# Dealing the projections of later heads to the attention steps by another measure, in a low-rank transformer block on eight cores

### Which function is being tuned?

```python
x = x + 0.5 * ffn(layernorm(x))          # ffn: sigmoid(xr @ Wr.T) * (relu(xk @ Wk.T)**2 @ Wv.T), token-shift mixes xr, xk
x = x + attn_block(layernorm(x))
x = x + 0.5 * ffn(layernorm(x))

# attn_block, 16 heads of 64, causal, S = 2048; projections of rank 48, output of rank 768, MLP of rank 512
x1 = layernorm(h)
Q, K, V = x1 @ q_U @ q_V + q_b, x1 @ k_U @ k_V + k_b, x1 @ v_U @ v_V + v_b   # per head
ctx = softmax(causal(Q @ K.T / 8)) @ V
h = h + ctx @ out_U @ out_V + out_b
h = h + gelu(layernorm(h) @ fc1_U @ fc1_V + fc1_b) @ fc2_U @ fc2_V + fc2_b
```

### What was edited?

The measure by which `fill` deals units to the steps is another. Before, a step's budget was a table value (4, 3.5 or 2) times a scale. Now it is an estimate in TensorE columns: `ratio` times the step's exponentials, less the step's own attention products; a step with few exponentials gets less than before relative to a full one. The ratio is 1.3 up to pair 3 and 1.2 in pairs 4 to 6 (in the old measure a full step there had 6 units of 512 columns up to step 87, then 5.4; now some 5.8, then 5.1). The merges, which could all be dealt from step 104 on, get start and due steps of their own: `A` one every two steps from step 94 to 116, `ob` at 118, `bo` at 120 and 125, `fb` at 126, each due four steps later. The 12 `W` units, dealt in the first 14 steps of the last pair at 6.4 pieces a step, may now be dealt to its 19 first steps at a ratio of 1.12. The instructions themselves are the same.

```diff
-    def weight(u):
-        return {"V": 0.75, "Wq": 1.5, "A": 1.5, "ob": 6, "bo": 6, "fb": 12}.get(u[0], 1)
-    def room(g):
+    def cost(u):
+        return {"V": 384, "Wq": 512, "A": 512, "ob": 2400, "bo": 3072, "fb": 3200}.get(u[0], 512) + 6.0
+    def room(g, ratio):
         j = [j for j in range(NB) if g % STEPS >= j * (j + 1)][-1]
         n = g % STEPS - j * (j + 1)
-        return 4.0 if n < 2 * j else 3.5 if n == 2 * j else 2.0
-    def fill(jobs, first, last, scale):
+        cols = 1024 if n < 2 * j else 896 if n == 2 * j else 384
+        return ratio * (4 * cols + 210.0) - (2 * cols + 500.0)
+    def fill(jobs, first, last, ratio):
         jobs, left, cur, i = list(jobs), 0.0, None, 0
         for g in range(first, last + 1):
-            left += scale(g) * room(g)
+            left += room(g, ratio(g))
...
-                n = min(matmuls(cur) - i, max(1, round(left / weight(cur))))
+                n = min(matmuls(cur) - i, max(1, round(left / cost(cur))))
                 slots[g].append((cur, i, i + n))
                 i += n
-                left -= n * weight(cur)
+                left -= n * cost(cur)
...
-    fill([(0, 1, u) for u in block_units(1)], 0, 1, lambda g: 8.0)
-    fill([(2, 5, u) for u in block_units(2)], 2, 5, lambda g: 3.2)
-    fill([(6, 11, u) for u in block_units(3)], 6, 11, lambda g: 2.1)
+    fill([(0, 1, u) for u in block_units(1)], 0, 1, lambda g: 5.0)
+    fill([(2, 5, u) for u in block_units(2)], 2, 5, lambda g: 2.3)
+    fill([(6, 11, u) for u in block_units(3)], 6, 11, lambda g: 1.65)
...
-    jobs += [(STEPS * 5 + 4, STEPS * 7 - 1, u) for i, u in enumerate(merge)]
-    fill(jobs, 11, STEPS * 7 - 1, lambda g: 1.5 if g < 88 else 1.35)
-    fill([(STEPS * 7, STEPS * 7 + 13, ("W", hc, h)) for hc in range(6) for h in range(2)],
-         STEPS * 7, STEPS * 7 + 13, lambda g: 1.6)
+    since = {"A": STEPS * 4 + 14, "ob": STEPS * 5 + 18, "bo": STEPS * 6, "fb": STEPS * 6 + 6}
+    for i, u in enumerate(merge):
+        g = since[u[0]] + (2 * i if u[0] == "A" else 5 * u[1] if u[0] == "bo" else 0)
+        jobs.append((g, g + 4, u))
+    fill(jobs, 11, STEPS * 7 - 1, lambda g: 1.3 if g < STEPS * 4 else 1.2)
+    fill([(STEPS * 7, STEPS * 8 - 2, ("W", hc, h)) for hc in range(6) for h in range(2)],
+         STEPS * 7, STEPS * 8 - 2, lambda g: 1.12)
```

### Where does the old version spend its time?

One profiled execution on the slowest core, in us unless ns is written; L12 is line 12 of the kernel. 1 busy time (PEld: TensorE's weight loads), 2 busy tenths in 40 slices (PEclk: granted clock), 3 DMA queues, 4 the chain that ended last, 5 costly groups with the idle time before them and its releaser, 6 DMA issues.

```text
span 1068.6 us, 16930 instructions; the slowest of 8 cores (1064.0 to 1068.6 us)
## 1 busy us (share of the span) xinstructions
PE 1016.2 (95%) x6278; PEld 459.5 (43%) x6278; DVE 549.5 (51%) x1013; ACT 537.0 (50%) x646; POOL 187.5 (18%) x185
## 2 busy tenths in 40 slices
PE   3999999999999999898998999999999999999998
PEld 1444444454444444344343444444444444444443
DVE  6568979654646546566368980012120433734523
ACT  2335354267777787876775454333333354341321
POOL 2021423400000001110022137670000000023030
PEclk9999999999999999999999999999999999999999
DMA  9982377642110116750087899952300026041212
GB/s 167 209 220 69 90 142 164 121 100 69 31 27 17 28 28 98 110 81 9 8 207 213 112 123 154 211 96 48 63 16 1 1 40 115 5 119 79 40 79 79
DMA packets 94686, 95.89 MB, mean 90 GB/s; under 512 B 67856, under 2 KB 75152, under 8 KB 93328
## 3 DMA queue, kind: packets, MB, share of 16 engines
q0 software_dynamic: 20112, 52.74, 27.4%
q1 hardware_dynamic: 74496, 42.07, 17.0%
HBM read 91.94 MB, written 16.78 MB: 102 GB/s over the span
## 4 chain that ended last, share of the span: by engine, by line
PE 74%; DVE 14%; issue 5%; ACT 4%; DMA 2%; SPq 1%; DVEq 0%; ACTq 0%
PE ub L905 11%; PE db L1414 10%; PE db L1380 10%; PE db L355 7%; PE db L369 7%; PE sd L1040 7%; PE db L381 6%; PE ct L1075 5%; PE ub L915 3%; DVE st L420 3%; PE db L1393 3%; ACT AT L1050 2%; PE db L1367 2%; PE db L1352 2%; PE ub L957 2%
## 5 line engine op out<-in xcount | busy, mean ns | idle before, releaser
L1050 ACT ACTIVATE AT<-sd 128x1024 bf16<-128x1024 f32 (+1 forms) x320 | 267.7, 897 | 83.2 <-PE sd L1040 82.8
L1463 ACT ACTIVATE HM<-db,csts 128x512 bf16<-128x512 f32 x128 | 80.8, 683 | 138.9 <-PE db L1380 138.9
L1414 PE MATMUL db<-HM,f2U 128*128 128x512 bf16 x512 | 120.3, 379 | 1.3 <-ACT HM L1463 1.3
L1380 PE MATMUL db<-P,f1V 128*128 128x512 bf16 x512 | 120.3, 379 | 1.0 <-ACT P L1451 1.0
L1040 PE MATMUL sd<-Qr,Kr 64*128 64x512 bf16 (+3 forms) x640 | 96.1, 352 | 9.3 <-ACT AT L1050 8.6
L1075 PE MATMUL ct<-AT,VA 128*64 128x512 bf16 (+3 forms) x640 | 87.1, 351 | 3.5 <-DVE AT L1057 3.5
L1414 PEld LDWEIGHTS db<-HM,f2U 128*128 128x128 bf16 x512 | 49.9, 98 | 62.1 <-issue 2.9
L1380 PEld LDWEIGHTS db<-P,f1V 128*128 128x128 bf16 x512 | 50.0, 98 | 61.7 <-issue 1.7
L1557 DVE CAST P<-db 128x1024 bf16<-128x1024 f32 x4 | 4.9, 1224 | 137.9 <-PE db L1414 137.9
L905 PE MATMUL ub<-x1T,Wq 128*64 128x512 bf16 x512 | 69.3, 389 | 1.8 <-DVE tta L409 1.6
L905 PE MATMUL ub<-x1T,kU 128*64 128x512 bf16 x512 | 67.2, 383 | 0.1
(11 more groups left out here) (161 smaller groups left out, 1335.4 us busy)
## 6 DMA issues: line engine op xcount, KB each, us to landing
S<-xs POOLq DMA_DIRECT2D x32, 512.0 KB, 10.1
xs<-X SPq DMA_DIRECT2D x4, 2048.0 KB, 9.2
x_out<-S SPq DMA_DIRECT2D x15, 512.0 KB, 2.6
wr<-wrT POOLq DMA_DIRECT2D x4, 1024.0 KB, 18.8
X<-x_in SPq DMA_DIRECT2D x2, 2048.0 KB, 13.9
f1V<-fc1V POOLq DMA_DIRECT2D x16, 256.0 KB, 4.4
f2U<-fc2U POOLq DMA_DIRECT2D x32, 128.0 KB, 6.3
CN<-cs SPq DMA_DIRECT2D x112, 24.0 KB
```

Of the source, the lines that this page charges most:

```text
L1050: act.activation(c3(AT[q % 4])[:, :, off:TB], c3(SD[q % 2])[:, :, off:TB], AF.Exp, scale=0.125)._wait_ge(a_qk, q + 1).then_inc(a_exp, 1)
L1380: m = pe.matmul(bank[:, TB * e:TB * (e + 1)], f1V[ic // 8][:, 1024 * pc + 128 * (ic % 8):1024 * pc + 128 * (ic % 8 + 1)], P1[b][:, TB * pc ...
L1414: m = pe.matmul(DB[2 + p2 // 2][:, TB * (p2 % 2):TB * (p2 % 2 + 1)], f2U[ic // 8][:, 512 * (ic % 8) + 128 * p2:512 * (ic % 8) + 128 * (p2 ...
L1463: m = act.activation(HM[i % 4][:, TB * e:TB * (e + 1)], DB[job_db[("H", b, i)]][:, TB * e:TB * (e + 1)], AF.Gelu_apprx_tanh, bias=scol("fc ...
```

### What were the times without the change?

| | before |
|---|---|
| median of 3 runs (range) | 1070.01 us (1068.91 to 1071.84) |
| profiled execution | span 1068.6 us on the slowest core, 1064.0 us on the fastest |
| PE busy | 1016.2 us, 95% of the span |
| DVE, ACT busy | 549.5 us (51%), 537.0 us (50%) |
| mean granted clock, by core | 0.992 to 0.995 |
| exponentials (ACT, L1050) | 320, 267.7 us together |
| score products (PE, L1040) | 640, first at 215.8 us, last at 571.9 us |

### What happened to the run time?

Run time stayed within half a per cent, up by 0.38%.

The changed kernel takes 1.0038 times the time of the kernel before (95% interval 1.0025 to 1.0052): about 4 us more, 1073.77 to 1075.42 us in the three undisturbed runs against 1068.91 to 1071.84 us in six runs of the kernel before. In the three other runs of the changed kernel a whole die ran at a lower clock (median of all six 1086.41 us); they are left out of every comparison here.

What follows compares the result with a forecast made beforehand. TensorE was taken to bound the kernel nearly everywhere; W spread, merges spread and steadier clock each win about 2.5 us, less 1.5 us charged: net 6 us, so 1064 us, 1057.5 to 1069.5 in 8 of 10 cases.

Steps and rivals of the forecast that it cites:

- Merges spread and drawn into the end of pair 4 win about 2.5 us.: End of pair 4 and around the bunched merges: A units drawn in and merges spread win about 2.5 us.
- W spread over the last pair wins about 2.5 of 3.5 us.: Last pair, after the W units run out: TensorE idles near 3.5 us; spreading W wins about 2.5.
- Charge 1.5 us for VectorE's copies and the later reload.: Near attention's end: busy VectorE also copies the last W units, S reloads start some 10 us later; costs 1.5 us.
- A steadier TensorE keeps 2.5 of 3.5 us of clock.: Around the bunched merges the clock drop costs some 3.5 us of full-speed work; steadier TensorE should keep 2.5.
- The early pairs get about what they had.: Early pairs of attention: they get about what they had before; no gain or loss was put on them.
- The strongest way to the other side: Late W copies and masks, reloads crowding phase 2's first transfers: 5 us more lost, 1075 us; slower by over 0.3%: 0.09.

### Why was the prediction wrong?

The forecast was 1064 us, 6 us faster, from filling steps in which TensorE idled for want of units. The kernel became 4 us slower. **The main cause is the spreading of the merges.** Most of the twelve short A units (four matmuls of 128 columns, 0.40 us) were put singly between long Q and K units. With two unit buffers, the unit behind an A must wait until VectorE has copied out the one before the A (0.75 us). TensorE's waits for such copies between 415 and 600 us rose from 2.6 to 8.0 us. With the merges bunched again and all else as changed, the kernel took 0.9996 of the time before instead of 1.0038, about 4.5 us less. That the wait is the cause, and not the dealing, was shown by leaving every unit in its step and moving only the products with V between the A unit and the next: 3.2 us came back.

With the new measure kept, the other two parts of the change were run in all four combinations. Times as ratios to the kernel before:

| | W units early | W units late |
|---|---|---|
| merges bunched | 0.9968 | 0.9996 |
| merges spread | 1.0020 | 1.0038 (the change) |

So the measure won 3.4 us, spreading the merges lost 4.5 to 5.6 us, and the late W units lost 1.9 to 3.0 us. In attention itself, from its first normalization on and at full clock, gain and loss cancel (338.8 us before, 339.1 after); what makes the changed kernel slower than the one before is then seen as 1.1 us more ahead of the first normalization, more clock lost in pair 5 and the dearer start of phase 2.

Point by point:

- **"Merges spread and drawn into the end of pair 4 win about 2.5 us."** This is the step that failed, in its sign. The idle time at the end of pair 4 was real, and the forecast took for granted that a unit put there costs only its matmuls. Pairs 4, 5 and 6 took 133.2 us with the A units spread and 129.0 us with them bunched, at full clock. With the merges spread alone, in the kernel before with its old measure, nothing was won either (1.0002 of the time, 0.9993 to 1.0011); there the units stood less densely, and only 5 of the 12 A units were enclosed by others. Before the change all twelve stood next to each other and waited only for one another's short copies (0.55 us each): 1.7 us in all.
- **"W spread over the last pair wins about 2.5 of 3.5 us."** The idle time went as foreseen (TensorE busy 4.92 of 5 us where it was 3.65), but pair 7 became only 1.3 us shorter, 39.0 to 37.7, and against the W units early with the new measure only 0.9 us. The kernel before ran its last steps at 1.83 us a step, the pace of the exponentials. A full step with four W pieces takes 2.0 to 2.35 us; TensorE's own work in it, from start to start, is 0.89 us of W pieces, 0.53 of products with V and 0.54 of scores, 1.96 us. The pieces put into such a step (0.89 us) were more than the idle time there (1.83 less 1.07, so 0.76 us), and the step no longer runs at the pace of the exponentials.
- **"Charge 1.5 us for VectorE's copies and the later reload."** The mechanism was right and the term too small. With the W units early again, and so the reload, the kernel took 1.0020 instead of 1.0038 of the time before: 1.9 us net, and 2.8 us with the 0.9 us that pair 7 lost by it; with the merges bunched in both, 3.0 us net. Two things make it up. (ScalarE writes the normalized rows of phase 2 as `zu`, a DMA transposes each into x2T, and TensorE multiplies with x2T.) The reload of eight S rows of 512 KB falls on these transposes: from the end of the fourth `zu` to the first product on x2T 3.4 us go by on every core of the kernel before and 3.4 to 5.9 us (mean 5.0) in the changed one. And behind the longer wait the clock falls once more: on the four cores that waited 3.2 to 4.1 us for x2T the rest of the kernel takes 472.1 to 472.4 us, on the four that waited 1.6 to 3.1 us it takes 470.5, as it did before (470.5 to 470.7). The reload alone made late, in the kernel before, cost 1.2 us, so by itself it explains less than half of this; the rest needs the W units late as well, and how it divides between their copies on VectorE and a TensorE that meets the transposes in another order stays open.
- **"A steadier TensorE keeps 2.5 of 3.5 us of clock."** On balance it did not. The places where the clock fell moved, and in pair 5 became dearer: on five of eight cores the pair took 50.5 to 51.4 us instead of 47.9, where before the change a core lost 0.4 to 2.5 us in pair 5 or 6. This too goes with the spread merges: with them bunched and all else as changed, pair 5 lost at most 1.7 us (45.6 to 47.3). In one place the step was right: with the late W units the clock no longer fell at the end of attention. From the last normalization to the first product on x2T 21.1 to 21.5 us go by in the kernel before, and 20.0 to 20.1 us on the cores of several runs that had neither that dip nor a long wait for x2T. The changed kernel won this 1.4 us and lost it again to the wait: 20.1 us on the one core that waited 1.6 us, 21.1 to 22.6 on the others. The metric is the slowest core, so more spread between cores counts in full.
- **"The early pairs get about what they had."** Pairs 0 to 3 became 4.0 us shorter, about as much as the V work that left them: 2.8 us of it went to pair 4 and 1.5 us to the stretch ahead of the first normalization.
- **The strongest way to the other side** named late copies, late masks and crowded transfers at the start of phase 2. The last part came true; the wait for masks did not grow (3.5 to 2.0 us), and the greater loss, the stalls around single A units, was not named.

For the slowest cores of the two profiles the sum closes: up to the first normalization 236.1 and 236.6 us, attention from there 340.4 and 341.7, to the first product on x2T 21.5 and 22.6, the rest 470.6 and 472.2; together 4.5 us, against 4.4 us between spans of 1068.6 and 1073.0. Up to the first normalization the cores of one execution differ by 4 to 5 us in either kernel, so that term says little for two single cores.

The chain that ended last shows the transposes that take over (start us, us, what). Kernel before, slowest core: ScalarE's fourth `zu`, then one transfer.

```profile
593.37 1.25 ACT zu L1444
594.68 3.05 DMA x2T<-zu
597.73 0.24 issue
597.98 7.07 PE db L1367 x32
```

Changed kernel, slowest core: the queue holds two transposes in turn before the last transfer.

```profile
588.99 5.10 SPq L1583
594.09 0.05 issue
594.18 3.05 SPq L1583
597.23 0.04 issue
597.32 3.26 DMA x2T<-zu
600.58 0.24 issue
600.82 5.30 PE db L1370 x16
```

The transposes come from SyncE's queue and the reloads from GpSimd's. In 575 to 600 us the DMA engines' share, as the profile counts it, is 1.03 to 1.07 on the cores of the changed kernel and 0.64 to 0.75 on those of the kernel with only the new measure. The Trainium skill, page "DMA: Bandwidth & Descriptors", section "SWDGE vs HWDGE vs iDMA", says that the software queue of GpSimd and the hardware queue of SyncE generate work for the same DMA engines. The trace agrees: with the reloads in flight a transpose held SyncE's queue for 5.10 us instead of 3.05.

The part of the change that was good is the measure itself. With the merges bunched and the W units early, the kernel took 0.9968 of the time before (0.9957 to 0.9979), 3.4 us less. Attention at full clock took 335.8 us there against 338.8, the stretch ahead of its first normalization 1.1 us more, and the clock fell at the end of attention on two cores instead of eight, so that the first product on x2T came 20.4 us (mean) behind the last normalization instead of 21.4.

### What carries over to other kernels?

A filler unit costs what it makes the next unit wait, not only its own matmuls. With two output buffers and densely packed steps, do not put a unit that is shorter than the copy out of a buffer alone between long ones; keep short ones together, or put other work on the same engine behind them. When idle time is filled, ask what the last filler holds up: here a reload over the filler's inputs came about 11 us later and met the next phase's first transfers. Judge each part of a combined change by itself: here one part won 3.4 us and two others hid it. And judge an idle engine by what a filled step will take, not by its idle time alone.

### What did the runs show of the hardware?

- After a wait of a few microseconds the clock fell, on some cores. On the changed kernel's slowest core TensorE waited 4.1 us for x2T, and in the 5 us from 600 the granted clock was 0.66; the median of its first twelve matmuls was 625 ns where others of the same form take 379 ns. The four cores that waited 3.2 us or more lost 1.6 to 1.9 us this way, the four that waited 1.6 to 3.1 us lost nothing. The length of the wait alone does not decide: with the V products moved, two cores waited 3.3 us and lost nothing, and with the reload alone made late one waited 3.0 us and lost 1.7.

```profile
L1370 PE MATMUL db<-x2T,f1U x12: 376/625/634, 600.8 to 604.9; 128*128 128x512 bf16 x12
```

  The Trainium skill, page "TensorE: Matmul & The Clock Gate", section "Part 1: The HAM clock gate (the "warmup" mystery)", puts it so: "the default state is throttled, and activity releases the throttle", with 1.2 and 2.4 GHz as the two levels. This trace agrees: the clock fell as TensorE came out of the wait and was full again, 1.00, in the 5 us from 605, with TensorE busy throughout.
- The clock also fell where TensorE never stopped for long. Before the change it was 0.53 in 505 to 510 us on the profiled core, after stretches in which TensorE was busy 8.4 to 8.6 of 10 us; the fall came at 502.8 us, with a wait of 1.6 us under way and none above 0.9 us in the 35 us before it. On the slowest core of the changed kernel it fell at 492.2 us (0.86 in 485 to 495) with TensorE busy 8.9 of 10 us and no single wait above 0.65 us in the 14 us before.
- In a step that takes ScalarE 1.83 us and TensorE 1.96 us, as in the last pair of the changed kernel, the two together took 2.0 to 2.35 us. Some of these steps came close to the pace of the slower engine, others took up to 0.4 us more; no run shows where that goes.
